# One ScalarE pass for the last norm's scale and shift, and expert slots in four parts, in a fused norm and mixture-of-experts kernel

## The edit

The rows that are stored and gathered are those before the last scale and shift (`cn`). GpSimd's two passes for them, `back_affine`, are gone; ScalarE applies scale and shift to the rows of a slot after TensorE has turned them, with one value for each partition, and VectorE makes their two parts. `c_parts` has two buffers. In GpSimd's group the second low half of the inputs now stands ahead of `rstd_h`. In a slot, gate and up go in four parts of 256 columns; part q and part q + 2 lie in the same banks of PSUM. The down product of a slot follows its own gate and up products, and an expert has one loop over all its slots in TensorE's program, where it had a copy for the first slot and a loop for the rest.

```diff
@@ -43,6 +43,8 @@
 HALVES = 2
 PPH = NPC // HALVES
 PER_SLOT = 2
+NQ = 4
+QF = FC // NQ
 NBUF = 4
...
@@ -236,10 +237,10 @@
         ps_token = bank[6][:, 0:NS]
         ps_gates = bank[7][:, 0:2 * NS].rearrange("p (v s) -> p v s", v=2)
 
-        ps_gate, ps_up = [bank[0], bank[2]], [bank[1], bank[3]]
+        ps_gate, ps_up = ([bank[b + 2 * (q & 1)][:, (q >> 1) * QF * P:((q >> 1) + 1) * QF * P] for q in range(NQ)]
+                          for b in range(2))
         ps_y = bank[4][:, 0:D]
-        ps_y_last = bank[6][:, 0:D]
-        ps_xt = bank[5][:, 0:2 * P].bitcast(F16).rearrange("p (c n) -> p c n", c=4)
+        ps_xt = bank[5][:, 0:KC * P].rearrange("p (k n) -> p k n", k=KC)
 
...
@@ -491,17 +494,11 @@
                                    in_hi[:, ds(g & 1, 1), cut].rearrange("p a k n -> p (a k) n"), ALU.subtract)\
                     .then_inc(in_lo_ready, 1)
 
-            def back_affine(g):
-                pool.wait_ge(cn_ready, g * GT + GT)
-                pool.wait_ge(c_hi_ready, g)
-                pool.wait_ge(c_lo_ready, g)
-                pool.tensor_tensor(c, cn, int_g[:, None, :].to_broadcast([P, GT, D]), ALU.mult).then_inc(c_scaled, 1)
-                pool.wait_ge(c_scaled, g + 1)
-                pool.tensor_tensor(c, c, int_be[:, None, :].to_broadcast([P, GT, D]), ALU.add).then_inc(c_ready, 1)
-
             def back_low(g):
                 pool.wait_ge(c_hi_ready, g + 1)
-                pool.tensor_tensor(c_parts[:, :, 1, :], c, c_parts[:, :, 0, :], ALU.subtract).then_inc(c_lo_ready, 1)
+                pool.tensor_tensor(c_parts[:, ds(g & 1, 1), :, 1, :].rearrange("p a j d -> p (a j) d"), cn,
+                                   c_parts[:, ds(g & 1, 1), :, 0, :].rearrange("p a j d -> p (a j) d"), ALU.subtract)\
+                    .then_inc(c_lo_ready, 1)
...
-                if has(g - 2):
-                    back_low(g - 2)
-                if has(g - 1):
-                    back_affine(g - 1)
                 if has(g + 1):
                     input_low(g + 1, 0)
+                    input_low(g + 1, 1)
                 if has(g + 2) and not opening:
                     rstd_h(g + 2)
-                if has(g + 1):
-                    input_low(g + 1, 1)
+                if has(g - 1):
+                    back_low(g - 1)
...
@@ -556,9 +550,7 @@
                 ins.then_inc(gates_made, 1)
                 pool.wait_ge(gates_made, gate_steps)
 
-            back_low(NG - 2)
             rstd_c_and_x(NG - 1, NG + 1, NG * 2 + 3)
-            back_affine(NG - 1)
             back_low(NG - 1)
...
@@ -702,7 +694,7 @@
 
                 act.wait_ge(cshift_ready, g + 1)
                 if has(g - 1):
-                    act.wait_ge(c_scaled, g)
+                    act.wait_ge(c_lo_ready, g)
                     act.wait_ge(cflip_done, g)
...
@@ -730,9 +722,11 @@
                         .then_inc(mid_ready, 1)
 
             def c_high(g):
-                act.wait_ge(c_ready, g + 1)
-                act.wait_ge(c_stored, g * 16)
-                act.activation(c_parts[:, :, 0, :], c, ACT.Copy).then_inc(c_hi_ready, 1)
+                act.wait_ge(cn_ready, g * GT + GT)
+                if has(g - 2):
+                    act.wait_ge(c_stored, g * 16 - 16)
+                act.activation(c_parts[:, ds(g & 1, 1), :, 0, :].rearrange("p a j d -> p (a j) d"), cn, ACT.Copy)\
+                    .then_inc(c_hi_ready, 1)
...
                     silu(g)
                 if has(g - 1):
                     flip_c(g - 1)
+                if has(g - 1):
+                    c_high(g - 1)
                 if has(g + 2):
                     norm_h(g + 2)
-                if has(g - 1):
-                    c_high(g - 1)
...
-            def hidden_parts(s, h, first=False, last=False):
-                act.wait_ge(gate_done, s * 2 + h + 1)
-                act.activation(silu_g[:, h, :], ps_gate[h][:, :], ACT.Silu, scale=1.0 / W_SCALE).then_inc(silu_done, 1)
-                if last and h == 1:
-                    gated(s - 1, y_end[0])
-                act.wait_ge(hidden_done, s * 2 + h + 1)
-                if not first:
-                    act.wait_ge(down_half if h == 0 else y_done, s)
-                act.activation(h_hi[:, h * HF:(h + 1) * HF, :], hidden[:, h, :].rearrange("p (c n) -> p c n", c=HF),
-                               ACT.Copy).then_inc(h_hi_done, 1)
-
-            def gated(s, place=None, rows=ps_y):
-
-                act.wait_ge(y_done, s + 1)
+            def rows_full(s):
+
+                act.wait_ge(xt_done, s + 1)
+                if not isinstance(s, int) or s:
+                    act.wait_ge(xt_ready, s)
+                for k in range(KC):
+                    act.activation(x_full[:, k, :], ps_xt[:, k], ACT.Identity, bias=cols[:, 10 + k:11 + k],
+                                   scale=cols[:, 8 + k:9 + k]).then_inc(x_full_done, 1)
+
+            def hidden_parts(s, first=False):
+
+                for q in range(NQ + 1):
+                    if q == NQ - 1:
+                        rows_full(s + 1)
+                    if q < NQ:
+                        act.wait_ge(gate_done, s * NQ + q + 1)
+                        act.activation(silu_g[:, q, :], ps_gate[q], ACT.Silu, scale=1.0 / W_SCALE).then_inc(silu_done, 1)
+                    if q == 1 and not first:
+                        act.wait_ge(y_done, s)
+                    if q >= 1:
+                        act.wait_ge(hidden_done, s * NQ + q)
+                        act.activation(h_hi[:, (q - 1) * QF:q * QF, :],
+                                       hidden[:, q - 1, :].rearrange("p (c n) -> p c n", c=QF), ACT.Copy).then_inc(h_hi_done, 1)
+
+            def gated(s, place=None):
+
                 if place is None:
                     act.wait_ge(ring_free, s + 1)
                     place = y_ring[:, ds(s & (RING - 1), 1), :].rearrange("p a d -> p (a d)")
-                act.activation(place, rows, ACT.Copy,
-                               scale=slot_gate[:, ds(s, 1)]).then_inc(y_ready, 1)
-
-            def pieces(s):
-
-                start, end = load_pieces(act, s)
+                act.wait_ge(y_done, s + 1)
+                act.activation(place, ps_y, ACT.Copy, scale=slot_gate[:, ds(s, 1)]).then_inc(y_ready, 1)
+
+            def pieces(start, end):
+
                 with act.If(start < end):
                     with act.Fori(start, end) as q:
                         act.wait_ge(stage_ready, (q >> PPH_BITS) + 1)
                         split_high(q)
 
             act.sem_inc(y_ready, 1)
-            for h in range(2):
-                hidden_parts(0, h, first=True)
-            total = load_total(act)
-            pieces(0)
+            rows_full(0)
+            hidden_parts(0, first=True)
+            act.wait_ge(ctl_ready, 1)
+            ahead = act.value_load(ctl[0:1, AHEAD:AHEAD + 1], min_val=E - 2, max_val=NSLOT - 2)
+            pieces(*load_pieces(act, 0))
             act.wait_ge(out_ready, 1)
-            with act.Fori(1, total - 1) as s:
-                for h in range(2):
-                    hidden_parts(s, h)
-                gated(s - 1)
-                pieces(s)
-
-            for h in range(2):
-                hidden_parts(total - 1, h, last=True)
-            gated(total - 1, y_end[1], ps_y_last)
+            gated(0)
+            with act.Fori(1, ahead) as s:
+                bounds = load_pieces(act, s)
+                hidden_parts(s)
+                pieces(*bounds)
+                gated(s)
+            bounds = load_pieces(act, ahead)
+            hidden_parts(ahead)
+            pieces(*bounds)
+            gated(ahead, y_end[0])
+            hidden_parts(ahead + 1)
+            gated(ahead + 1, y_end[1])
 
 
@@ -1098,10 +1107,12 @@
                 ins.then_inc(route, 1)
                 dve.wait_ge(route, steps)
 
-            def rows_out(s, dst=x_t):
-
-                dve.wait_ge(xt_done, s + 1)
-                v.tensor_copy(dst, ps_xt).then_inc(xt_ready, 1)
+            def rows_out(s):
+
+                dve.wait_ge(x_full_done, s * KC + KC)
+                v.tensor_copy(x_t[:, 0:KC], x_full[:]).then_inc(x_hi_done, 1)
+                dve.wait_ge(x_hi_done, s + 1)
+                v.tensor_tensor(x_t[:, KC:2 * KC], x_full[:], x_t[:, 0:KC], ALU.subtract).then_inc(xt_ready, 1)
...
+            def product(s, q, first):
+                dve.wait_ge(up_done, s * NQ + q + 1)
+                dve.wait_ge(silu_done, s * NQ + q + 1)
                 if not first:
-                    dve.wait_ge(h_lo_done, s * 2 + (h - 1))
-                v.scalar_tensor_tensor(hidden[:, h, :], ps_up[h][:, :], H_SCALE / W_SCALE, silu_g[:, h, :],
+                    dve.wait_ge(h_lo_done, s * NQ + (q + 1 - NQ))
+                v.scalar_tensor_tensor(hidden[:, q, :], ps_up[q], H_SCALE / W_SCALE, silu_g[:, q, :],
                                        ALU.mult, ALU.mult).then_inc(hidden_done, 1)
 
-            def low_part(s, h):
```

(190 more changed lines are left out.)

## The program it belongs to

```python
# T = 2048 tokens of width D = 256; 8 experts of width 1024, the best two of each token
def _mlp_ln(s, W1, b1, W2, b2, g, b):
    h = jax.nn.silu(s @ W1 + b1) @ W2 + b2
    return _ln(h, g, b)                       # (h - mean) * rsqrt(var + eps) * g + b
...
    cat = jnp.concatenate([w[0] * h, w[1] * t, w[2] * m, w[3] * n, w[4] * r, w[5] * s], axis=-1)
    c = _mlp_ln(cat, int_W1, int_b1, int_W2, int_b2, int_g, int_be)
...
    logits = jnp.einsum('bth,eh->bte', c, router_w) + router_b
    topv, topi = jax.lax.top_k(logits, TOP_K)
    gates = jax.nn.softmax(topv, axis=-1)
    def body(acc, inputs):                    # over the experts
        e, gw, uw, dw = inputs
        w = jnp.sum(gates * (topi == e), axis=-1)
        h = jax.nn.silu(jnp.einsum('bth,fh->btf', c, gw)) * jnp.einsum('bth,fh->btf', c, uw)
        y = jnp.einsum('btf,hf->bth', h, dw)
        return (acc + y * w[..., None], None)
    return x + out
```

## Baseline

| what | value |
|---|---|
| time, median of 3 runs (lowest, highest) | 490.76 us (489.68, 490.98) |
| the profiled execution: its time, its span | 493.78 us, 490.7 us |
| mean granted TensorE clock of it | 0.954 of full speed |
| busy: TensorE, VectorE, GpSimd, ScalarE | 88%, 56%, 47%, 42% of the span |
| group loop, 96 to 120 us: busy TensorE, VectorE, GpSimd, ScalarE | 21.95, 21.10, 15.55, 12.26 us |
| slots, 200 to 300 us: busy TensorE, VectorE, GpSimd, ScalarE | 100.0, 57.5, 46.0, 51.1 us |
| first gate product of the first slot; last work of TensorE on the chain | 169.9 us; the chain of waits leaves TensorE at 472.8 us |

### Profiler output for the unedited kernel

One profiled execution on the slowest core, in us unless ns is written; L12 is line 12 of the kernel. 1 busy time (PEld: TensorE's weight loads), 2 busy tenths in 40 slices (PEclk: granted clock), 3 DMA queues, 4 the chain that ended last, 5 costly groups with the idle time before them and its releaser, 6 DMA issues.

```text
span 490.7 us, 15062 instructions
## 1 busy us (share of the span) xinstructions
PE 433.8 (88%) x5172; PEld 388.2 (79%) x5173; DVE 275.7 (56%) x582; ACT 207.9 (42%) x352; POOL 232.6 (47%) x296
## 2 busy tenths in 40 slices
PE   2788879999998989999999999967999998999970
PEld 2356757777854789999999999966899997999960
DVE  1799867887539455555555555552356566343420
ACT  2723444555561035555554545443154545333320
POOL 4966756566756204535454544441154544434331
PEclk9989978999999699999999999999799999999995
DMA  7997261010004403355425543551416521212121
GB/s 238 349 322 275 66 229 42 19 43 23 33 33 150 162 1 104 82 161 163 112 79 158 162 106 89 160 162 25 140 33 162 160 32 36 29 31 32 29 32 11
DMA packets 18042, 52.43 MB, mean 107 GB/s; under 512 B 2822, under 2 KB 11398, under 8 KB 15916
## 3 DMA queue, kind: packets, MB, share of 16 engines
q1 hardware_dynamic: 9964, 38.49, 23.1%
q0 software_dynamic: 8048, 13.51, 14.2%
HBM read 45.30 MB, written 8.91 MB: 110 GB/s over the span
## 4 chain that ended last, share of the span: by engine, by line
PE 61%; issue 3%; DVE 1%; DMA 1%; POOL 0%; ACT 0%; POOLq 0%; ACTq 0%; DVEq 0%
PE bank L1445 39%; PE bank L1455 18%; PE bank L1433 2%; PE bank L1423 1%; PE bank L1249 1%; DMA out<-area_n,idx_end 1%; PE bank L1418 1%; DVE area_h L1207 0%; POOL out L638 0%; DVE area_h L1212 0%; ACT area_h L796 0%; ACT area_n L805 0%; DVE scatter_i L1196 0%; DVE slot_gate L1199 0%; DVE slot_gate L1198 0%
## 5 line engine op out<-in xcount | busy, mean ns | idle before, releaser
L1445 PE MATMUL bank<-area_h,w_hi 128*128 128x128 f16 x2240 | 196.8, 222 | 12.0 <-issue 10.7
L1445 PEld LDWEIGHTS bank<-area_h,w_hi 128*128 128x128 f16 x2240 | 154.8, 99 | 15.2 <-issue 11.8
L1445 PE MATMUL bank<-area_h,w_lo 128*128 128x128 f16 x1120 | 156.3, 222 | 0.0
L1455 PE MATMUL bank<-w_hi,area_h 128*128 128x256 f16 x560 | 103.3, 273 | 0.0
L796 ACT ACTIVATE area_h<-area_h 128x512 f16<-128x512 f32 x70 | 44.1, 630 | 127.3 <-DVE area_h L1207 109.8
L1445 PEld LDWEIGHTS bank<-area_h,w_lo 128*128 128x128 f16 x1120 | 87.9, 99 | 0.0
L584 POOL DMA_INDIRECT rows_of<-c_rows,idx_next x33 | 37.0, 1122 | 106.3 <-PE bank L1433 106.3
L1024 DVE SCALAR_TENSOR_TENSOR w_lo<-staged,w_hi (+1 forms) x64 | 60.6, 984 | 40.9 <-ACT w_hi L698 40.9
L1455 PE MATMUL bank<-w_lo,area_h 128*128 128x256 f16 x280 | 76.5, 273 | 2.2 <-issue 2.2
L621 POOL DMA_INDIRECT out<-area_n,idx_now x33 | 52.7, 1597 | 28.3 <-POOL area_n L615 16.2
L1212 DVE TENSOR_TENSOR area_h<-area_h 128x512 f16<-128x512 f32 x70 | 48.1, 688 | 25.5 <-ACT area_h L796 25.5
(11 more groups left out here) (202 smaller groups left out, 569.1 us busy)
## 6 DMA issues: line engine op xcount, KB each, us to landing
staged<-in_moe_w SPq DMA_DIRECT2D x16, 1536.0 KB, 7.0
c_rows<-w_lo SPq DMA_DIRECT2D x8, 256.0 KB, 2.2
area_h<-in_x SPq DMA_DIRECT2D x1, 1536.0 KB, 17.6
area_x<-in_x_cols SPq DMA_DIRECT2D x5, 256.0 KB, 2.8
w_hi<-in_mlp_w SPq DMA_DIRECT2D x1, 768.0 KB
w_lo<-in_int_w SPq DMA_DIRECT2D x1, 768.0 KB, 12.9
area_x<-in_x_cols SPq DMA_DIRECT2D x1, 768.0 KB, 16.1
w_hi<-in_id_rows SPq DMA_DIRECT2D x1, 576.0 KB, 19.6
```

Of the source, the lines that this page charges most:

```text
L1445: last = mm(ps[:, f * P:(f + 1) * P], part[:, col:col + P], rows[:, xp * KC + k, :], start=(i == 0), stop=(i == 3 * KC - 1))
L1455: last = mm(y, hid[:, f, :], w[:, at:at + D], start=(f + i == 0), stop=(f == FC - 1 and i == 2))
```

## Measured

New time over old: 0.9631, so faster.

The changed kernel takes 473.05 us (median of 4 runs, 469.82 to 473.88) against 490.75 us: a ratio of 0.9631, with a 95% interval of 0.9584 to 0.9678. That is 17.7 us less, where 10 us were forecast.

The account below looks back on a forecast made before the run. TensorE was taken to pace the groups, with waits for GpSimd, and to run the slots without gaps apart from stalls. The terms summed as 490.8 - 5 - 3 - 2.5 + 1 = 481 us, range 472 to 492.

Parts of the forecast that it names:

- Groups: Loop ahead of the slots: TensorE's wait of about 1.1 us a group for GpSimd's second low half goes, -5 us.
- Stalls in the slots: TensorE's stalls with no releaser, one of 4.4 us, look like first entries into code copies; fewer copies give -3 us, loosely.
- End: After the last slot: the last scatter waits for its own rows alone, about 2.5 us sooner, with down in the slot itself.
- First slot: Start of the slots: its turned rows now go through ScalarE and two VectorE passes, costing +1 us.
- The chain behind the last part: End of each slot: five steps, 2.2 us with handovers, fit under the down product's 2.6 us by only 0.4 us.
- The strongest way to a slower kernel: Five steps or weight pieces run longer, each of 35 slots waits 0.5 us: 17 us more, 498 us; chance of slower 0.14.

## Looking back

### Why the direction was right and the gain larger than forecast

The forecast was 481 us, with 472 to 492 as its range; the kernel takes 473.05 us. The main cause of the 17.7 us is twofold. Ahead of the slots, GpSimd's queue no longer holds up TensorE: the second low half stands ahead of the power that waits for VectorE, and two passes of 1.1 us a group are out of the queue. With both put back the kernel took 484.8 us, some 12 us more (0.9895 of the time before, against 0.9631). In the slots, TensorE's program has five copies of the slot's code in place of nine, and the long stalls that nothing in the profile ends are gone: with the copies alone put back it took 482.5 us, some 9 us more. With all three put back it was at 1.008 of the time before (1.0044 to 1.0117), so the rest of the change (scale and shift on ScalarE, four parts, the down product in its own slot, two buffers) gains nothing.

- **Groups, forecast -5, measured -8.5.** The step said that TensorE's wait of 1.1 us a group for the low half goes, and that VectorE gives some back. The wait went, 8.0 us to none, one of them 3.2 us long and not 1.1. What gives back is 2.9 us of waiting for ScalarE's normed rows, not VectorE. These come to -5.1, so the waits alone match the forecast. The clock was left out of it: behind the waits of 3.24 and 1.22 us two sets of products ran for the most part at 1.2 GHz, at 4.7 and 4.1 us where 2.4 us is the full-speed time, and without those waits the granted clock stays at 1.00. That is 4.0 us more. The forecast gave the order the leading part; it is one of two. Either the order or the passes put back made the slots start 4 to 5 us later, and the order alone in the kernel before gained 4.5 us in the profile and 0.7% in the timing.
- **Stalls in the slots, forecast -3, measured about -9.** The guess was that the stalls come at first entries into copies of the slot's code. That the copies cause them is shown; its size was the step that missed most, and "first entries" fits only in part. One stall of 4.4 us had been taken for the sum. There were four long ones, 12.9 us with a short gap behind the second, and the matmuls behind the first two ran at half clock for a while: behind the first, 47 took 4.1 us where 48 take 2.7. Of the four one came at the return to a loop used before and one at the second use of a copy, while three copies were first entered without a stall. Restarts at a new expert (3.5 us in all) and one late set of weights (1.7 us) are what the changed kernel pays. The Trainium skill, "Runtime: NRT & Kernel Launch", section "Instruction fetch mechanics", says that a taken branch whose target is outside the instructions at hand has to wait for them to be fetched. The traces agree in the packets of the instruction queue, 23 with the copies, 10 without, 24 with them put back, and in a stall of 7.1 us on the way back to code used long before, with the copies put back; loops that go back to the slot just done show no gap.
- **End, forecast -2.5 by a shorter wait for the scatter of the last slot but one.** This step had half of the reason. The last rows were scaled only at 478.46 us, and that scatter had landed at 478.58, so as things stood it held back almost nothing (0.1 us). What made the rows late was the stall of 2.19 us one matmul behind the start of the last down product. Without it they would have been ready at about 477 us, an estimate: VectorE's last low part was done at 474.97, 12 matmuls take 1.3 us, and 0.6 us lie between the last matmul and the scaled rows. The scatter would then have held them back by 1.6 us. Two releasers came within 0.1 us of each other, and taking away one of them would have gained next to nothing. The change took away both: the last down product runs through, and the last scatter waits only for its own rows. From the start of that product to the end of the span it was 18.0 us and is 15.3, 2.7 us less; the stall counted above lies in this stretch, so the two items overlap.
- **First slot, forecast +1.** Its turned rows now take 0.81 us on ScalarE and 0.73 on VectorE; by the chain of waits it is 1.7 us from the turning to the first gate product in place of 1.3, since three matmuls that only keep TensorE busy stood there anyway: +0.4.
- **The chain behind the last part, forecast to fit with 0.4 us to spare.** It fits: 2.1 us measured against 2.2 estimated, under 2.6 us of down product. The strongest way to a slower kernel, a wait of 0.5 us in each of 35 slots, did not come: TensorE waited 1.0 us in all for VectorE's products, in two slots.

The slots themselves, 8.2 us each, did not get shorter. They were full of matmuls before and are now, and the parts and the new place of the down product only had to do no harm.

Left open: why the kernel with everything put back is 0.8% slower than before, whether the parts and the new place of the down product cost that or the passes put back weigh more than those taken out; why some entries into a copy stall and others do not; and which code each of the instruction packets brings. That the stalls are time for fetching code is argued from the packets and the place of the stalls; what the runs show is that they come and go with the copies. The changed kernel was timed beside the kernel before, but not in the same sitting as the variants, so the single steps of 2 to 4 us are known less well than those of 9 and 12.

### What to carry to other kernels

Add up every stall of the bounding engine that has no releaser before putting a price on a change of its program, and count how many copies of a large loop body the program has: here five bodies with a short restart each beat nine. In an engine's queue that several others wait for, put what is ready ahead of what waits, and look at the longest wait, not only at the common one. When a chain blames a DMA at the end, compare its landing with the time at which the data for the next step were ready.

### What was not expected of the hardware

The stalls that come with more copies of the slot's code do not sit exactly at the jump. Before, TensorE stopped for 4.40 us behind the first matmul of a first-slot copy, for 2.07 us behind the third of another, and for 2.19 us behind the first matmul of the last down product. When the copies were put back into the changed kernel, the stalls gathered in one of 7.1 us behind a wait for weights, and it was 7.14 us in both kernels that had the copies back.

The clock also fell behind waits shorter than 3 us. In the groups, where TensorE is otherwise some 90% busy, each wait of 1.8 us and more was followed by a stretch at 1.2 GHz: 3.24 us before, 1.81 us with the order put back, 3.34, 1.94 and 1.84 us with order and passes put back. The length of the wait alone does not tell it for shorter ones: 1.22 us before was followed by such a stretch, 1.21 us with order and passes put back and four waits of 1.5 us with the passes put back were not. No wait of 1.15 us or less was.
